# A new order for the opening of a cross-attention and mixture-of-experts kernel

## The edit

The operations of the opening are put in another order on four engines. TensorE transposes tile 1's probabilities after tile 0's q/k projections. ScalarE rounds four pieces of Wv ahead of tile 0's exponentials, the others between tile 0's steps, and does tile 1's exponentials after tile 0's gates. VectorE takes tile 0's maxima ahead of the statistics of tiles 2 to 7, and tile 1's maxima and bias behind tile 0's steps. GpSimd takes low parts of pieces 0 to 2, VectorE those of 3 to 7. `f_value` of tile 0 waits for each piece at the first head that reads it, where head 0 waited for all.

```diff
--- before.py
+++ after.py
@@ -322,6 +322,7 @@
         set_dve, set_pool = sem("set_dve"), sem("set_pool")
 
         HEAD_TILES = 2
+        WV_DVE, WV_POOL = (3, 4, 5, 6, 7), (0, 1, 2)
         xs_bn, xs_mv, xs_r, xs_hat = sem("xs_bn"), sem("xs_mv"), sem("xs_r", 9), sem("xs_hat", 2)
         xs_tp, xs_n, xs_proj = sem("xs_tp"), sem("xs_n", 2), sem("xs_proj")
         xs_qk, xs_sa, xs_s = sem("xs_qk", 3), sem("xs_sa"), sem("xs_s")
@@ -581,8 +582,11 @@
                     pe.wait_ge(f_low.sem, f_low.at(i))
                     if first(i):
                         pe.wait_ge(xs_x2.sem, xs_x2.at(1))
-                        pe.wait_ge(wv_split.sem, 3)
-                        pe.wait_ge(wv_split_dve.sem, 5)
+
+                if first(i) and h % 2 == 0 and h // 2 in WV_DVE:
+                    pe.wait_ge(wv_split_dve.sem, WV_DVE.index(h // 2) + 1)
+                if first(i) and h % 2 == 0 and h // 2 in WV_POOL:
+                    pe.wait_ge(wv_split.sem, WV_POOL.index(h // 2) + 1)
 
                 hi, lo = srcT_hi[:, i % 2], srcT_lo[:, i % 2]
                 pe.matmul(Y[h % 2], hi, wv_hi[:, h, :], start=True, stop=False)
@@ -752,15 +756,14 @@
             x_values(0, 0)
             x_values(0, 1)
             x_otrans(0)
-            x_ptrans(1)
             x_out(0)
-
             g_transpose(0)
             pe.wait_ge(loads["wsel"].sem, 16)
             g_logits(0)
             pe.wait_ge(loads["qk"].sem, 32)
             f_project(0, 0)
             f_project(0, 1)
+            x_ptrans(1)
             x_values(1, 0)
             x_values(1, 1)
             x_otrans(1)
@@ -1097,21 +1100,21 @@
             x_center(1)
             x_norm(0)
             x_norm(1)
+            round_wv(0, 4)
             x_exp(0)
             x_att_copy(0)
-            round_wv(0, 2)
-            x_exp(1)
-            round_wv(2, 5)
+            round_wv(4, 6)
             x_ot_copy(0)
-            x_att_copy(1)
-            round_wv(5, 6)
+            round_wv(6, 7)
             x_keep(0)
+            round_wv(7, 8)
             x_src(0)
             g_src(0)
             g_src_hi(0)
             g_logit(0)
             g_plus_one(0)
-            round_wv(6, 8)
+            x_exp(1)
+            x_att_copy(1)
             f_q_out(0)
             f_k_out(0)
             x_ot_copy(1)
@@ -1442,22 +1445,24 @@
             dve.wait_ge(set_pool.sem, 1)
             x_blocks(0)
             x_blocks(1)
-            x_stats(HEAD_TILES, TILES)
             dve.wait_ge(loads["vec"].sem, 16 * VEC_LOADS)
             x_bias(0)
             x_soft(0)
+            x_stats(HEAD_TILES, TILES)
+            wv_low(3)
+            wv_low(4)
+            x_divide(0)
             x_soft(1)
-            for k in range(3):
-                wv_low(k)
-            x_divide(0)
             x_end(0)
+            dve.wait_ge(fs_r.sem, fs_r.at(0))
+            wv_low(5)
+            wv_low(6)
+            f_low_part(0)
             x_bias(1)
-            wv_low(3)
-            f_low_part(0)
             g_top2(0, 0, 13)
-            wv_low(7)
             x_divide(1)
             x_end(1)
+            wv_low(7)
             tile(0, None, 1, 2)
             for i in range(1, TILES - 2):
                 tile(i, i - 1, i + 1, i + 2)
@@ -1673,17 +1678,16 @@
             pool.memset(go3[:], 0.0).then_inc(set_pool.sem, 1)
             pool.wait_ge(set_pool.sem, 1)
             x_rstd(0, 0, HEAD_TILES)
-            x_rstd(1, HEAD_TILES, TILES)
 
             def wv_low(k):
                 pool.wait_ge(wv_rounded.sem, k + 1)
                 pool.tensor_tensor(wv_lo[:, 2 * k:2 * k + 2, :], wv_raw[:, 2 * k:2 * k + 2, :],
                                    wv_hi[:, 2 * k:2 * k + 2, :].bitcast(F32), ALU.subtract).then_inc(wv_split.sem, 1)
 
-            wv_low(4)
+            for k in WV_POOL:
+                wv_low(k)
+            x_rstd(1, HEAD_TILES, TILES)
             f_rstd(0)
-            wv_low(5)
-            wv_low(6)
             g_gates(0)
             tile(0, None, 1, 2)
             for i in range(1, TILES - 2):
```

## What the kernel has to compute

```python
def moe_attn(x, Wq, Wk, Wv, Wo, Wsel_v, Wsel_o):     # 16 heads, 8 experts, head size 64
    q = rope(einsum('bsd,hdp->bhsp', x, Wq))
    k = rope(einsum('bsd,hdp->bhsp', x, Wk))
    gv = gate(x, Wsel_v)                             # sigmoid, top 2 of 8 experts kept
    v = einsum('bsd,bhse,hedp->bhsp', x, gv, Wv)
    att = softmax(einsum('bhsp,bhtp->bhst', q, k) / sqrt(64))
    o = einsum('bhst,bhtp->bhsp', att, v)
    go = gate(x, Wsel_o)
    return einsum('bhsp,bhse,hepd->bsd', o, go, Wo)

x = x + xattn(layernorm(x), ctx, mask)               # 16 heads of 8, masked keys
x = x + ffn(layernorm(x))                            # ffn: moe_attn, norm, relu net, norm
```

## Where the time went without the edit

| what | value |
|---|---|
| median of 3 runs | 443.41 us (442.18 to 445.94) |
| profiled execution: time, span | 443.18 us, 441.4 us |
| busy shares PE, DVE, ACT, POOL | 89%, 79%, 49%, 72% |
| granted TensorE clock, mean of the profiled run | 0.956 of full |
| granted clock 25 to 40 us / 70 to 240 us | 0.50 / 1.00 |
| first value matmul (`f_value(0, 0)`, line 588) | 57.31 us |

### Its profile

One profiled execution on the slowest core, in us unless ns is written; L12 is line 12 of the kernel. 1 busy time (PEld: TensorE's weight loads), 2 busy tenths in 40 slices (PEclk: granted clock), 3 DMA queues, 4 the chain that ended last, 5 costly groups with the idle time before them and its releaser, 6 DMA issues.

```text
span 441.4 us, 9405 instructions
## 1 busy us (share of the span) xinstructions
PE 394.4 (89%) x3624; PEld 275.1 (62%) x3624; DVE 347.2 (79%) x663; ACT 216.7 (49%) x550; POOL 318.0 (72%) x377
## 2 busy tenths in 40 slices
PE   0763689999999999999999898899999999999964
PEld 0562358778788787687887656656565554554543
DVE  2533969889888998898989889899998874883734
ACT  1277344647648466566483354554644444343331
POOL 4034357878879688788887997769989994794711
PEclk9955879999999999999999999999999999999969
DMA  8900000000000000000002014600000000000000
GB/s 289 398 3 1 1 1 1 1 1 1 2 2 1 1 1 2 3 1 1 1 1 97 1 48 145 189 4 3 0 1 0 1 3 0 1 12 2 13 0 24
DMA packets 5308, 13.94 MB, mean 32 GB/s; under 512 B 784, under 2 KB 1936, under 8 KB 5264
## 3 DMA queue, kind: packets, MB, share of 16 engines
q1 hardware_dynamic: 5264, 13.35, 8.8%
HBM read 12.83 MB, written 0.52 MB: 30 GB/s over the span
## 4 chain that ended last, share of the span: by engine, by line
PE 75%; DVE 10%; POOL 6%; ACT 5%; issue 2%; DMA 1%; POOLq 0%; DVEq 0%; SPq 0%; ACTq 0%
PE ps L795 23%; PE ps L588 6%; PE ps L590 5%; PE ps L589 5%; PE ps L563 5%; PE ps L787 4%; PE ps L663 3%; PE ps L498 3%; PE ps L620 3%; PE ps L532 3%; PE ps L596 3%; PE ps L868 2%; POOL gy L1644 2%; PE ps L520 2%; PE ps L873 2%
## 5 line engine op out<-in xcount | busy, mean ns | idle before, releaser
L1307 DVE TENSOR_TENSOR gy<-ps,gate 128x512 f32<-128x512 f32 x128 | 84.9, 684 | 11.0 <-PE ps L590 8.3
L1644 POOL TENSOR_TENSOR gy<-gy 128x512 f32<-128x512 f32 x62 | 81.8, 1319 | 13.2 <-DVE gy L1307 13.1
L1710 POOL TENSOR_TENSOR g_lo<-gy,g_hi 128x512 fp32r<-128x512 f32 x54 | 71.0, 1338 | 12.9 <-ACT g_hi L1138 12.6
L1578 DVE TENSOR_TENSOR gy<-ps,oT_all 128x512 f32<-128x512 f32 x84 | 54.6, 681 | 15.5 <-PE ps L787 15.3
L588 PE MATMUL ps<-wv_hi,srcT_hi 128*128 128x512 f32 x128 | 59.2, 462 | 4.4 <-DVE gy L1307 3.4
L1138 ACT ACTIVATE g_hi<-gy 128x512 fp32r<-128x512 f32 x54 | 33.8, 630 | 37.1 <-DVE gy L1578 25.8
L589 PE MATMUL ps<-wv_lo,srcT_hi 128*128 128x512 f32 x128 | 51.0, 399 | 0.0
L590 PE MATMUL ps<-wv_hi,srcT_lo 128*128 128x512 f32 x128 | 51.0, 398 | 0.0
L1646 POOL TENSOR_TENSOR gy<-gy 128x256 f32<-128x256 f32 x62 | 47.1, 759 | 4.9
L795 PE MATMUL ps<-g_lo,wo_hi 64*128 64x512 f32 x160 | 50.4, 626 | 0.0
L1710 POOL TENSOR_TENSOR g_lo<-x_att,g_hi 128x512 fp32r<-128x512 f32 x26 | 34.6, 1334 | 10.2 <-ACT g_hi L1138 10.0
(11 more groups left out here) (204 smaller groups left out, 853.7 us busy)
## 6 DMA issues: line engine op xcount, KB each, us to landing
oT_all<-in_Wv SPq DMA_DIRECT2D x8, 512.0 KB, 11.4
big_w<-in_Wo SPq DMA_DIRECT2D x8, 512.0 KB, 3.6
x_all<-in_x SPq DMA_DIRECT2D x1, 512.0 KB, 3.5
c_all<-in_ctx SPq DMA_DIRECT2D x1, 512.0 KB, 4.3
gy<-in_mask SPq DMA_DIRECT2D x1, 512.0 KB, 6.1
Wq_sb<-in_Wq SPq DMA_DIRECT2D x1, 512.0 KB, 7.1
Wk_sb<-in_Wk SPq DMA_DIRECT2D x1, 512.0 KB, 7.9
late_w<-in_const_sel SPq DMA_DIRECT2D x1, 512.0 KB, 3.5
```

The source lines that it names most:

```text
L1307: dve.tensor_tensor(gy[:, h % 4], Y[h % 2].rearrange("p (e n) -> p e n", e=E), gate[:, i % 2, 0, h, :].unsqueeze(2).broadcast_to([P, E, HD ...
L1578: dve.tensor_tensor(g_ring[(STEPS * hf + s) % RING], BC[s % 4], oT_all[:, 2 * quad + pair, hf * HTOK:(hf + 1) * HTOK], ALU.mult).then_inc( ...
L1644: pool.tensor_tensor(g[:, :, 0:4, :], g[:, :, 0:4, :], g[:, :, 4:8, :], ALU.add).then_inc(f_es.sem, 1)
L1710: pool.tensor_tensor(g_lo[:, q % 4, :], g_ring[(STEPS * hf + s) % RING], g_hi[:, q % 4, :].bitcast(F32), ALU.subtract).then_inc(p_lo.sem, 1)
```

## Timing with the edit

Faster: a run takes 1.5% less time than it did.

The changed kernel took 437.45 us (median of 4 runs, 436.59 to 439.39) against 442.82 us before; the ratio is 0.9853, with a 95% interval of 0.982 to 0.9885. The profiled execution has a span of 434.8 us, 6.6 us under the one before.

The account below looks back on a forecast made before the run. A chain of small steps handed between engines bounds the first 57 us; the first value matmul at 50.5 to 53 us against 57.31 gains 4.3 to 6.8 us, carried unchanged to the end: 437.6 us, from 434.8 to 441.0.

Parts of the forecast that it names:

- a gain of 4.3 to 6.8 us: At the first value matmul: start at 50.5 to 53 us against 57.31, so 4.3 to 6.8 us gained.
- Everything behind the opening shifts as a block: Behind the first 57 us: nothing depends on absolute time, so the opening's gain or loss reaches the end unchanged.
- Tile 0's exponentials about 1 us earlier: ScalarE, opening: tile 0's maxima no longer follow six tiles' statistics, so its exponentials start about 1 us before 22.52.
- Three low parts waited for tile 1's exponentials: VectorE before the change: three low parts ahead of tile 0's division waited for tile 1's exponentials, 31.14 to 34.53 us.
- The four roundings ahead of the exponentials fit: ScalarE, opening: four roundings fit before tile 0's exponentials, as Wv's pieces landed about one every 1.3 us.
- The division 4.7 us earlier, the logits near 37.4: Tile 0: values end near 32 us, division starts 4.7 us earlier, logits move from 43.54 to about 37.4.
- The term for tile 1's transposes: TensorE, tile 0's path to the output projection: tile 1's transposes leave it, 1.7 us gained.
- Tile 1 pays some of the gain back: After the projections, to 43.3 us: tile 1's transposes (1.0 to 2.0), copy (1.0) and values (2.04 to 3.59) come serially.
- Tile 1's serial steps give 50.5 to 53 us: From projections' end at 43.3 us: transposes, copy, values, then 2.9 us from division, put the first value matmul there.
- Awaiting pieces of Wv singly adds nothing, since all are split by then: TensorE, tile 0's first value matmuls: waiting for each piece of Wv by itself gains nothing, all being split already.

## Afterwards

### Why the forecast of the time held, and where some of its steps did not

The forecast was 437.6 us, and 437.45 us were measured. The main cause is the order of the two tiles: before, tile 0's division stood in VectorE's list behind tile 1's maxima and three low parts of Wv (what is left of a piece after rounding), and the last of these needed a rounding that stood behind tile 1's exponentials in ScalarE's list. So it came 3.3 us after its values were ready; now it comes 0.05 us after. With tile 1's softmax put back in between and all else of the change kept, the first value matmul came at 53.98 us instead of 50.55: this order carries 3.43 of the 6.76 us by which the change moved it.

That the two times agree to 0.2 us is in part luck. The forecast took the middle of a gain of 4.3 to 6.8 us. The profiled executions show 6.76, its upper end, while the medians differ by 5.4 us and the changed kernel's runs lie up to 2.8 us apart.

- **Everything behind the opening shifts as a block: right.** From the first value matmul to the end of the span it was 384.1 us before and 384.3 us after.
- **Tile 0's exponentials about 1 us earlier: right.** They started 1.38 us earlier, and with the maxima alone moved ahead of six tiles' statistics the first value matmul came 1.4 us earlier (55.91 against 57.31 us).
- **Three low parts waited for tile 1's exponentials: right for one of them.** Two ran at once and ended at 33.37 us, just as tile 0's values did (33.36). VectorE then idled 2.13 us for the rounding of the third, and that one ended right before the division at 36.65.
- **The four roundings ahead of the exponentials fit: right.** ScalarE ended them at 14.63 + 3.89 = 18.5 us, and then idled 2.6 us until the maxima were there at 21.1. Put into the kernel before alone, they brought the division forward by 1.7 us, and by about 2.2 us from a like start; so they are a help where low parts stand in the way, and not the cause of the whole.
- **The division 4.7 us earlier, the logits near 37.4: nearly.** They came 4.63 us earlier and at 37.94. The terms as written, 43.54 - 4.7 - 1.7, add up to 37.1 and not 37.4. The term for tile 1's transposes was too large: 1.7 us were taken off, 0.97 us were gained. The copy between transpose and output projection, which ran under those transposes, is now waited for (about 0.35 us), and the projection's two matmuls, no longer right behind other matmuls, hold the chain for 0.81 us instead of 0.44.
- **Tile 1 pays some of the gain back: it did not.** From the logits to the first value matmul it took 12.61 us, against 13.77 before, though tile 1's transposes, copy and values had joined the chain. Before, tile 1's division had waited 2.94 us after its values, behind the choice of tile 0's gates and the last low part in VectorE's list; after the change it follows 0.04 us behind its values.
- **Tile 1's serial steps give 50.5 to 53 us: right, at the early end.** The terms as written add up to 50.2 to 52.8. The projections ended at 43.46 us (43.3 was forecast). Transposes took 0.98, the copy 1.03 and the values 2.06 us at the full clock, and from the division to the first value matmul it took 2.93 us (2.9 was forecast); the start was 50.55.
- **Awaiting pieces of Wv singly adds nothing, since all are split by then: wrong.** The low part of the last piece had moved behind tile 1's residual addition on VectorE and ended at 51.95 us, 1.4 us after the first value matmul began. With one wait for all pieces put back, TensorE waited 1.54 us more. The forecast read the order of waits on TensorE, and not what the same change had put in VectorE's list. It didn't cost the sum, which had counted on a start right behind that addition.

How the parts add up: 3.43 (order of the tiles), 1.54 (single waits, with the last low part behind the addition) and 1.4 (maxima first) are 6.4 of 6.76 us. The three were measured from two different kernels, from one trace each, and 1.54 us is the price of the wait with the last low part in its new place, not what both moves gain over the kernel before. So the agreement is no proof. The part of early rounding inside the new order was not tried by itself.

### What to carry to other kernels

Where engines work through fixed lists, look for an operation whose input is ready long before it starts, and read what stands ahead of it in its own list: here 3.3 us of idle values pointed to another tile's softmax and to a weight split that no one needed yet. Move the leading tile's chain ahead on all engines at once, and hide the second tile's steps under the leader's long matmuls. When a last piece of preparation moves off the path, its consumer must wait for each piece by itself, or part of the gain is handed back, 1.54 us here.

### What the runs showed of the hardware that had not been expected

VectorE and GpSimd held each other up. In the timeline before the change, GpSimd computed a low part from 41.99 to 44.34 us, and a small addition of VectorE on two tiles of SBUF took 1.89 us:

```profile
41.99 2.35 POOL L1680 TENSOR_TENSOR wv_lo<-oT_all,wv_hi 128x1024 fp32r<-128x1024 f32 x1
...
42.59 1.89 DVE L1193 TENSOR_TENSOR x_s<-x_all,params 128x128 f32<-128x128 f32 x1 [1.75 <-ACT c_all L951]
```

After the change GpSimd was idle at that point, and it took 0.28 us:

```profile
38.94 0.28 DVE L1196 TENSOR_TENSOR x_s<-x_all,params 128x128 f32<-128x128 f32 x1
...
50.92 1.08 POOL L1620 TENSOR_TENSOR f_ve<-f_mv,eps_t 128x1 f32<-128x1 f32 x1 [2.50 <-DVE f_mv L1235]
```

What this was worth in the 6.76 us was not measured by itself. In the trace before, the first case cost little: the reciprocal behind it began at 45.74 us, and the logits that it needed were ready only at 45.61. But a comparison of VectorE that took 1.29 us there and 0.42 after the change, beside GpSimd's low part from 46.63 to 48.99 us, stands on the chain to tile 1's late division.

The granted clock rose at different times behind the same work. In the changed kernel and in the run with one wait for all pieces, TensorE's rows agree to 0.01 us from 24.6 to 38.9 us, and yet the clock was at 1.00 (2.4 GHz) from 41 us in one and only from 44 us in the other. Ahead of these rows the two differ: the clock had fallen to 0.50 (1.2 GHz) by 24 us in the changed kernel, and by 20 us in the other. The rows are those of the stretches (start and end, length, busy us and count of PE, PEld, DVE, ACT, POOL, then the granted clock, DMA share and GB/s), first of the changed kernel, then of the other:

```profile
40.00:41.00 1.00, 1.00 (x2) 0.39 (x2) 0.97 (x1) 1.00 (x7) 0.00 (x0) 0.60 0.03 8
41.00:42.00 1.00, 1.00 (x3) 0.38 (x2) 0.97 (x2) 1.00 (x7) 0.00 (x0) 1.00 0.00 0
```

```profile
42.00:43.00 1.00, 1.00 (x2) 0.34 (x1) 0.93 (x3) 1.00 (x7) 0.00 (x0) 0.50 0.00 0
43.00:44.00 1.00, 1.00 (x3) 0.51 (x2) 0.93 (x3) 0.26 (x2) 0.00 (x0) 0.78 0.00 0
44.00:45.00 1.00, 1.00 (x6) 0.53 (x5) 0.91 (x3) 0.00 (x0) 0.00 (x0) 1.00 0.00 0
```

That made the projections 4.33 us long in one and 5.64 us in the other, so differences of about 1 us between two such openings can come from the clock alone.
